# Loading the first graph's rows by partition halves and interleaving its transposes with the weight product

## What was changed

- x of the first graph: four transfers instead of two. Each half (tiles 0, 1 and tiles 2, 3) is cut by partitions, 0 to 63 on SyncE's queue and 64 to 127 on ScalarE's; tiles 0, 1 go first on both.
- The columns of the query bias, key bias and mask come by a transfer of their own (128 rows of 48 bytes), behind x on ScalarE's queue; wq keeps only the bias column that M0 needs.
- The later loads of SyncE's queue (value weights, the second graph's x and so on) wait for two tiles' statistics instead of four.
- VectorE: statistics of the first half as they were, then statistics of the second, then the small bias product, and only then the rest for each half. ScalarE normalises one tile of each half.
- The transposes of a half write a bank of their own (tiles side by side, both blocks of columns), and the relu splits work by half, not by block.
- TensorE: transposes of half 0, one late warm-up, the bias matmuls, M0 block 0, transposes of half 1, M0 block 1, the last bias product, then the projection, which now waits for both halves.

```diff
+        hT_half = [ps[:, BANK_TR + half, :].rearrange("p (k i) -> p k i", k=KD) for half in range(2)]
...
-            sp.dma_start(x_in[0][:, X_PARTS[1]], x_rows[0][:, X_PARTS[1]]).then_inc(x_landed[0][1], DMA)
+            for half, tiles in enumerate(X_PARTS):
+                sp.dma_start(x_in[0][0:P // 2, tiles], x_rows[0][0:P // 2, tiles]).then_inc(x_landed[0][half], DMA)
             sp.wait_ge(const_ready, 3)
-            sp.dma_start(wq_sb[:], wq_cols).then_inc(wq_landed, DMA)
-            sp.wait_ge(stats1, T)
+            sp.dma_start(wq_sb[:], wq_bqs).then_inc(wq_landed, DMA)
+            sp.wait_ge(stats1, T // 2)
             sp.dma_start(wvT_sb[:], wvT.rearrange("(p k) d -> p k d", p=P)).then_inc(wv_landed, DMA)
             sp.dma_start(x_in[1][:], x_rows[1]).then_inc(x_landed[1][0], DMA)
...
-            nc.scalar.dma_start(x_in[0][:, X_PARTS[0]], x_rows[0][:, X_PARTS[0]]).then_inc(x_landed[0][0], DMA)
+            for half, tiles in enumerate(X_PARTS):
+                nc.scalar.dma_start(x_in[0][P // 2:P, tiles], x_rows[0][P // 2:P, tiles]).then_inc(x_landed[0][half], DMA)
+            nc.scalar.dma_start(cols_sb[:], cols).then_inc(cols_landed, DMA)
...
-            normalise1(first, TILES1[3])
-            for k in range(KD):
+            normalise_first(1, 1)
+            hT_high_half(0)
+            normalise_first(3, 2)
+            m0_high(0)
+            hT_high_half(1)
+            m0_high(1)
...
+            dve.wait_ge(x_landed[0][0], 2 * DMA)
+            stats(first, 0)
+            stats(first, 1)
+            moments1_half(0)
+            variance1_half(0)
+            dve.wait_ge(x_landed[0][1], 2 * DMA)
+            stats(first, 2)
+            stats(first, 3)
+            dve.wait_ge(cols_landed, DMA)
+            nc.vector.tensor_tensor(bqbk_1[:], bk_col[:, 1:2], bq_col[:, 1:2], ALU.mult).then_inc(bqbk_ready, 1)
...
+            dve.wait_ge(rstd1_half, 1)
+            dve.wait_ge(mean1_ready, 1)
+            first_nmr(1)
+            normalise_first(0)
+            moments1_half(1)
+            variance1_half(1)
+            dve.wait_ge(rstd1_half, 2)
+            dve.wait_ge(mean1_ready, 2)
+            first_nmr(3)
+            normalise_first(2)
+            hT_low_half(0)
+            m0_low(0)
+            hT_low_half(1)
+            m0_low(1)
...
             warm_up(WARM_UPS)
-            pe.wait_ge(var1_half, 1)
-            warm_up(LATE_WARM_UPS)
...
+            pe.wait_ge(const_ready, 3)
+            transpose_first_half(0)
+            warm_up(LATE_WARM_UPS)
+            pe.wait_ge(bqbk_ready, 2)
+            nc.tensor.matmul(ps[:, BANK_BIAS, KD:KD + 1], ones[:], bqbk_col[:], start=True, stop=True)
+            pe.wait_ge(cols_landed, DMA)
             pe.wait_ge(wq_landed, DMA)
             score_bias(0)
             pe.wait_ge(wk_landed, DMA)
-            for k in range(KD):
-                accumulate(ps[:, BANK_M0 + k, 0:D + 1],
-                           [(wk_rows[:, q, k * P:(k + 1) * P], wq_bq[:, q]) for q in range(KD)]).then_inc(m0_psum, 1)
-            pe.wait_ge(const_ready, 3)
-            transpose_first_h()
-            score_bias(1)
...
+            m0_block(0)
+            transpose_first_half(1)
+            m0_block(1)
+            score_bias(1).then_inc(bias_psum, 1)
+
+            def project_first_s():
+                (hh, hl), bank = hT[0], BANK_SPROJ[0]
+                pe.wait_ge(hTh_ready, 2)
+                for q in range(KD):
+                    pe.wait_ge(m0_ready, q + 1)
+                    for k in range(KD):
+                        cols = slice(k * P, (k + 1) * P)
+                        accumulate(ps[:, bank + k], [(M0h[:, q, cols], hh[:, q]), (M0l[:, q, cols], hh[:, q])],
+                                   begins=q == 0, ends=False)
+                pe.wait_ge(hTl_ready, 2)
...
```

More of the change, by code:

```diff
@@ L27, in count, with graph_layers_kernel @@
         return self.number * per + k
-def graph_layers_kernel(nc, x, adj, adjT, nodemask, wq_cols, wk, wvT, bv, wqkT, wv1, out):
+def graph_layers_kernel(nc, x, adj, adjT, nodemask, cols, wq_bqs, wk, wvT, bv, wqkT, wv1, out):
     B, N, D = x.shape
@@ L34, in graph_layers_kernel @@
     VC = D + 2
-    C_BK = KD * (D + 1)
-    C_MASK = C_BK + KD
+    C_BQ, C_BK, C_MASK = 0, KD, 2 * KD
     INV_SCALE = 1.0 / float(D) ** 0.5
-    WARM_UPS, LATE_WARM_UPS = 13, 2
-    assert T == 4 and KD == 2 and B == 2 and wq_cols.shape[1] == C_MASK + B * T
+    WARM_UPS, LATE_WARM_UPS = 13, 1
+    assert T == 4 and KD == 2 and B == 2 and cols.shape[1] == C_MASK + B * T and wq_bqs.shape[1] == KD * (D + 1)
     x_rows = x.rearrange("b (p t) d -> b p t d", p=P)
@@ L83, in graph_layers_kernel @@
         ident, ones, neg_half = sb("ident", [P, P]), sb("ones", [P, P]), sb("neg_half", [P, T])
-        wk_sb, wq_sb = sb("wk_sb", [P, KD * D]), sb("wq_sb", [P, C_MASK + B * T])
+        wk_sb, wq_sb = sb("wk_sb", [P, KD * D]), sb("wq_sb", [P, KD * (D + 1)])
+        cols_sb = sb("cols_sb", [P, C_MASK + B * T])
         wk_rows = wk_sb[:].rearrange("p (k d) -> p k d", k=KD)
-        wq_bq = wq_sb[:, 0:C_BK].rearrange("p (k d) -> p k d", k=KD)
-        bk_col, mask_col = wq_sb[:, C_BK:C_MASK], wq_sb[:, C_MASK:C_MASK + B * T]
+        wq_bq = wq_sb[:].rearrange("p (k d) -> p k d", k=KD)
+        bq_col, bk_col = cols_sb[:, C_BQ:C_BQ + KD], cols_sb[:, C_BK:C_BK + KD]
+        mask_col = cols_sb[:, C_MASK:C_MASK + B * T]
         mask_scaled = sb("mask_scaled", [P, B, T])
@@ L134, in graph_layers_kernel @@
         mask_landed = [sem(f"mask_landed{i}") for i in range(B)]
+        cols_landed = sem("cols_landed")
         wq_landed, wk_landed, wqk_landed = sem("wq_landed"), sem("wk_landed"), sem("wqk_landed")
@@ L169, in graph_layers_kernel @@
         y_by_pool, y_by_dve, stored = sem("y_by_pool"), sem("y_by_dve"), sem("stored")
-        X_PARTS, HALVES, TILES1 = (slice(0, 2), slice(2, 4)), (1, 0), (2, 3, 0, 1)
-        DVE_XN1 = T - 1
+        X_PARTS = slice(0, 2), slice(2, 4)
+        HALF_COLS = slice(0, 2 * P), slice(2 * P, 4 * P)
+        DVE_XN1 = T // 2
         ACT_XN2 = T // 2
@@ L244, in _ @@
                                     pattern=[[-1, P]], channel_multiplier=1).then_inc(const_ready, 1)
-            for half, part in enumerate(HALVES):
-                power_half(half, X_PARTS[part])
+            for half, tiles in enumerate(X_PARTS):
+                power_half(half, tiles)
             power(ve1, rstd1, var1, 1, rstd1_ready)
@@ L265, in _, with normalise1_second @@
         def _(act):
-            def normalise1(n, t):
-                act.wait_ge(nmr1_ready, n.count(1, 1))
-                nc.scalar.activation(xn[:, t], x_in[n.number][:, t], ACT.Identity, bias=nmr1[:, t:t + 1],
+            def normalise1_second(t):
+                act.wait_ge(nmr1_ready, 3)
+                nc.scalar.activation(xn[:, t], x_in[1][:, t], ACT.Identity, bias=nmr1[:, t:t + 1],
                                      scale=rstd1[:, t:t + 1]).then_inc(xn_by_act, 1)
@@ L275, in normalise2, with hT_high_half @@
                                          scale=rstd2[:, t:t + 1]).then_inc(xn2_by_act, 1)
+            def hT_high_half(half):
+                act.wait_ge(hT_psum, half + 1)
+                cols = HALF_COLS[half]
+                nc.scalar.activation(hT[0][0][:, :, cols], hT_half[half], ACT.Relu
+                                     ).then_inc(hTh_ready, 1)
             def hT_high(n, k):
@@ L321, in softmax_v, with normalise_first, m0_high @@
                                      ).then_inc(sv_ready, 1)
-            nc.scalar.dma_start(x_in[0][:, X_PARTS[0]], x_rows[0][:, X_PARTS[0]]).then_inc(x_landed[0][0], DMA)
+            for half, tiles in enumerate(X_PARTS):
+                nc.scalar.dma_start(x_in[0][P // 2:P, tiles], x_rows[0][P // 2:P, tiles]).then_inc(x_landed[0][half], DMA)
+            nc.scalar.dma_start(cols_sb[:], cols).then_inc(cols_landed, DMA)
             act.wait_ge(const_ready, 3)
             nc.scalar.dma_start(wk_sb[:], wk).then_inc(wk_landed, DMA)
-            normalise1(first, TILES1[3])
-            for k in range(KD):
+            def normalise_first(t, nmr_done):
+                act.wait_ge(nmr1_ready, nmr_done)
+                nc.scalar.activation(xn[:, t], x_in[0][:, t], ACT.Identity, bias=nmr1[:, t:t + 1],
+                                     scale=rstd1[:, t:t + 1]).then_inc(xn_by_act, 1)
+            def m0_high(k):
                 act.wait_ge(m0_psum, k + 1)
                 nc.scalar.activation(M0h[:, k], ps[:, BANK_M0 + k, 0:D], ACT.Identity).then_inc(m0h_ready, 1)
-            hT_high(first, 0)
-            hT_high(first, 1)
+            normalise_first(1, 1)
[4 more added lines that the diff above has]
+            m0_high(1)
             act.wait_ge(wv_landed, DMA)
@@ L340, in _ @@
             nc.scalar.activation(wqkh[:], wqkT_sb[:], ACT.Identity).then_inc(wqkh_ready, 1)
-            normalise1(second, 0)
+            normalise1_second(0)
             v_high(first, 0)
```

(90 more changed lines are left out.)

## The computation

```python
h = jnp.maximum(_layernorm(x, axis=-1), 0.0)          # x: (16, 512, 256) f32
# layer 0: biases Wq_b, Wk_b, Wv_b are not zero
query = jnp.einsum('bnd,od->bno', h, Wq_w) + Wq_b
keyt  = jnp.einsum('bnd,od->bno', h, Wk_w) + Wk_b
value = jnp.einsum('bnd,od->bno', h, Wv_w) + Wv_b
weight = adj * jnp.exp(jnp.einsum('bqd,bkd->bqk', query, keyt))
weight = weight / jnp.sum(weight, axis=2, keepdims=True)
x = x + jnp.einsum('bqk,bkd->bqd', weight, value)
h = jnp.maximum(_layernorm(x, axis=-1), 0.0)
# layer 1
q, k = jnp.split(h @ Wqk, 2, axis=-1)
w = mask / sqrt(256) * jnp.einsum('bid,bid->bi', q, jnp.einsum('bij,bjd->bid', adj, k * mask[:, :, None]))
x = x + jax.nn.softmax(w, axis=1)[:, :, None] * (h @ Wv)
```

## Baseline

| what | us |
|---|---|
| time, median of 3 runs | 78.38 (78.13 to 78.91) |
| the profiled execution: its time / span of its slowest core | 78.31 / 76.5 |
| spans of the 8 cores | 75.5 to 76.5 |
| TensorE busy, VectorE busy, ScalarE busy, GpSimd busy | 72.1, 57.0, 32.3, 23.8 |
| x (first graph) issued on both queues / first read by VectorE | 0.74 / 5.14 |
| power of the first half / of the second half on GpSimd (start, duration) | 6.64, 0.71 / 8.02, 0.89 |
| last normalised tile of the first graph on ScalarE (start, duration) | 9.14, 0.60 |
| second graph's x issued / landed after | 7.68 / 6.4 |
| part of the chain that ended last: from 21.67 to 73.69, all but 0.05 us is TensorE | |

### Profiler output for the unedited kernel

One profiled execution on the slowest core, in us unless ns is written; L12 is line 12 of the kernel. 1 busy time (PEld: TensorE's weight loads), 2 busy tenths in 40 slices (PEclk: granted clock), 3 DMA queues, 4 the chain that ended last, 5 costly groups with the idle time before them and its releaser, 6 DMA issues.

```text
span 76.5 us, 1223 instructions; the slowest of 8 cores (75.5 to 76.5 us)
## 1 busy us (share of the span) xinstructions
PE 72.1 (94%) x432; PEld 63.7 (83%) x432; DVE 57.0 (74%) x171; ACT 32.3 (42%) x62; POOL 23.8 (31%) x27
## 2 busy tenths in 40 slices
PE   4999999999899999999999999999999999999950
PEld 4997888996588899999978889998888788899940
DVE  0039869679899936999886999498988978984460
ACT  0600284658999709002569885000055051405400
POOL 4003400050299200000589999400600000126400
PEclk9999999999999999999999999999999999999999
DMA  0693089897899999900000000000000000000563
GB/s 0 194 218 140 4 242 278 285 358 142 74 152 341 293 366 412 402 21 9 0 0 0 4 0 0 0 0 0 0 0 9 0 0 0 0 4 0 206 224 118
DMA packets 3174, 8.60 MB, mean 112 GB/s; under 512 B 352, under 2 KB 992, under 8 KB 2784
## 3 DMA queue, kind: packets, MB, share of 16 engines
q1 hardware_dynamic: 2880, 8.00, 35.6%
q10 hardware_dynamic: 288, 0.52, 2.5%
HBM read 7.48 MB, written 1.05 MB: 111 GB/s over the span
## 4 chain that ended last, share of the span: by engine, by line
PE 69%; issue 10%; DMA 6%; DVE 4%; ACT 4%; POOL 2%; POOLq 0%
PE ps L674 65%; DMA x_in<-x 6%; PE ps L681 4%; ACT xn L268 3%; DVE st L395 2%; POOL rstd L216 1%; ACT vh L289 1%; POOL rstd L220 1%; DVE x L664 1%; DVE ve L408 0%; DVE mom L400 0%; DVE mom L405 0%; DVE nmr L422 0%; PE ps L846 0%; PE ps L842 0%
## 5 line engine op out<-in xcount | busy, mean ns | idle before, releaser
L216 POOL TENSOR_TENSOR rstd<-ve,neg_half 128x4 f32<-128x4 f32 x3 | 3.5, 1179 | 24.1 <-DVE ve L408 24.1
L232 POOL TENSOR_TENSOR adj_in<-adj_in,mask_all 128x512 f32<-128x512 f32 x8 | 10.1, 1297 | 1.0 <-DVE xn L428 1.0
L674 PE MATMUL ps<-vl,Ph 128*128 128x256 f32 x32 | 7.9, 281 | 0.0
L674 PE MATMUL ps<-vh,Ph 128*128 128x258 f32 x32 | 7.9, 282 | 0.0
L851 PE MATMUL ps<-ones 128*128 128x128 f32 x30 | 6.2, 391 | 1.1 <-POOL ones L239 1.0
L237 POOL TENSOR_TENSOR x<-sv,x 128x256 f32<-128x256 f32 x4 | 3.0, 744 | 13.6 <-ACT sv L320 13.5
L851 PEld LDWEIGHTS ps<-ones 128*128 128x128 f32 x30 | 5.8, 298 | 1.3 <-POOL ones L239 1.0
L395 DVE BATCH_NORM_STATS2 st<-x_in 128x6 f32<-128x256 f32 x8 | 2.9, 416 | 4.8 <-DMA x_in<-x 4.8
L674 PE MATMUL ps<-hTh,sTh 128*128 128x512 f32 x16 | 6.5, 405 | 0.0
L466 DVE TENSOR_TENSOR ps<-ps,adjT_in 128x512 f32<-128x512 f32 x8 | 5.4, 694 | 1.3 <-ACT ps L294 1.3
L674 PE MATMUL ps<-hTl,sTh 128*128 128x512 f32 x16 | 6.3, 396 | 0.0
(11 more groups left out here) (149 smaller groups left out, 201.6 us busy)
## 6 DMA issues: line engine op xcount, KB each, us to landing
adj_in<-adj SPq DMA_DIRECT2D x2, 1024.0 KB, 17.9
adjT_in<-adjT SPq DMA_DIRECT2D x2, 512.0 KB, 9.7
adjT_in<-adjT SPq DMA_DIRECT2D x1, 1024.0 KB, 18.1
x_in<-x SPq DMA_DIRECT2D x1, 512.0 KB, 6.4
wqkT_sb<-wqkT SPq DMA_DIRECT2D x1, 512.0 KB, 7.4
mask_all<-nodemask SPq DMA_DIRECT2D x2, 256.0 KB, 15.6
out<-x SPq DMA_DIRECT2D x2, 256.0 KB, 2.4
out<-x SPq DMA_DIRECT2D x4, 128.0 KB, 2.0
```

What stands on the lines that cost most here:

```text
L216: nc.gpsimd.tensor_tensor(rstd[:], ve[:], neg_half[:], ALU.pow).then_inc(rstd_sem, 1)
L232: nc.gpsimd.tensor_tensor(adj_t, adj_t, mask_all[n.number][:], ALU.mult).then_inc(adjm_ready, 1)
L674: mm = nc.tensor.matmul(out_ap, stationary, moving, start=begins and i == 0, stop=ends and i == len(pairs) - 1)
```

## Forecast, written ahead of the run

The prediction took TensorE to bound the kernel, almost without a break from 21.67 to 73.69 us. Stalls removed (0.67 us) less a later projection (0.3 us) gave about 0.35 us net, so 78.0 us, range 77.2 to 79.1 us.

## On the chip

The kernel now needs 6.7% more time.

The changed kernel takes 84.15 us (median of 6 runs, 83.22 to 84.91) against 78.57 us of the kernel before, a ratio of 1.067 (95% interval 1.060 to 1.075). It is 5.6 us slower. The prediction was 78.0 us. The profiled execution of the changed kernel took 83.22 us and is the shortest of the six.

A forecast was written before the change was run, and what follows sets the result against it.

The forecast's parts named there:

- First half of x about 0.9 us earlier, at 4.2 us: First graph's load: tiles 0 and 1, first on both queues, land about 0.9 us before the 5.14 us of before.
- The rest of the chain to the first transposes: First graph, from landing at 4.2 us: statistics, moments and variance, small bias product, normalising; transposes start at about 7.6 us.
- Then the same 4 us of work, with a late warm-up of 0.3 us: TensorE before the projection: bias products, M0 and eight transposes still take 4 us, a 0.3 us late warm-up behind the start.
- The projection 0.3 us later, at 11.6 us: First graph on TensorE: projection begins at about 11.6 us instead of 11.31 us, costing 0.3 us.
- Two stalls behind it, 0.67 us, go away: TensorE after the projection: earlier second-graph x removes 0.24 us at first scores and 0.43 us before transposes at 20.57 us.
- The rival: an idle stretch throws TensorE back, 79.7 us: Gap between warm-ups and first transposes: pre-projection work takes about 2 us longer, 79.7 us; slower by over 1% had 0.19.

## Review

### Why the prediction was wrong

**The main cause.** TensorE stood idle for 1.8 to 4.2 us between its warm-ups and the first transposes (4.09 us on the slowest core). Its clock fell from 2.4 to 1.2 GHz on every core, and the roughly 4 us of work before the projection (bias products, M0, transposes) took 6.5 us. Nothing but 15 more warm-up products took the changed kernel from 84.15 to 80.72 us, with the clock at 0.996 to 1.000 on every core of the profiled execution: 3.4 of the 5.6 us lost. The Trainium skill, "TensorE: Matmul & The Clock Gate", Part 1, has the throttled state as the default, and says that "activity releases the throttle"; the trace agrees in that the granted clock reads 0.50 only behind idle stretches; for the very start it reads 1.00, and there only weight loads of 333 ns speak for a lower clock.

**The rest** is lateness that a full clock does not cure. The first half of x was there at 4.15 us, but with x cut in four pieces its second half was read only at 7.43 us and the bias columns at 9.14 us, and VectorE's order put the small product of those columns ahead of all normalising. With x in two transfers by tiles as before and 20 warm-ups instead of 13, the kernel took 78.87 us, 0.7% above the kernel before. The two causes are not simply added: the lateness is also what makes the gap so long. With x in two transfers by tiles and the 13 warm-ups kept, it took 82.12 us; with x in four pieces and the small bias product moved behind the normalising, 82.03 us.

Step by step:

- *First half of x about 0.9 us earlier, at 4.2 us.* The 4.2 us are right (4.00 to 4.46 us over the cores), but earlier only for half of them. In the kernel before, cores 1, 3, 4 and 7 read x from 4.92 to 5.16 us, and they gained 0.7 to 1.0 us. Cores 0, 2, 5 and 6 had read it from 3.93 to 4.12 us already and gained nothing; core 0, the slowest of the changed kernel, went from 3.97 to 4.15 us (its line of before, columns start, duration, engine, line, what, idle before):

```profile
3.97 0.75 DVE L395 BATCH_NORM_STATS2 st<-x_in 128x6 f32<-128x256 f32 x2 [3.01 <-DMA x_in<-x]
```
- *The rest of the chain to the first transposes (statistics of both halves, bias product, normalising) adds up to 7.6 us.* This step failed. It took the second half and the columns to be there whenever VectorE came to them, which puts two waits at nothing; they were 1.79 and 0.96 us late, and the transposes started at 10.41 us, 2.8 us off. The work in the chain was sized well: with x in two transfers, where nothing waited, it took 3.3 us from the first reading of x to the transposes on all eight cores, and the sum had 3.4 us. The columns took 6.9 us to land for 6 KB. The small transfer itself is not what makes the second half late: with the columns sent inside the transfer of the query weights the second half was still read at 7.04 to 7.39 us on four cores (82.71 us in all), while with x in two transfers the same small transfer landed in 3.2 to 4.2 us.
- *Then the same 4 us of work, with a late warm-up of 0.3 us.* This is the other step that failed: the sum has it at the full clock. There it is right, 3.90 us with 15 more warm-ups (the 0.3 us are named, but not added, and were not needed); as it ran it took 6.50 us on the slowest core, and 5.57 to 7.22 us over all cores.
- *The projection 0.3 us later, at 11.6 us.* Wrong by 5.3 us: 16.91 us. Where the data came early and the clock held, it was right: 11.4 to 11.5 us on four cores of the run with x in two transfers and 13 warm-ups.
- *Two stalls behind it, 0.67 us, go away.* Right for the core it was read from: from projection to the end of the second graph's transposes 9.59 us instead of 10.36 us, 0.77 us less. But in the kernel before only that core, core 4, waited for the second graph's x; five of the others already took the shortest time from the projection to these transposes (8.6 us, against 9.26 us on core 4). As they had spans of up to 76.0 us beside its 76.5 us, the kernel could gain some 0.5 us at most from it. And on the slowest core of the changed kernel a projection 5.6 us later would have given the data time in any case. No core of any run with the changed loads waited there, those with the projection at 11.4 us included.
- *The rival: an idle stretch throws TensorE back, 79.7 us.* The mechanism was the right one, but it was given as an unlikely case with one term too small and one missing. The slower work cost 2.6 us on the slowest core (1.7 to 3.3 us over all cores), 2 us had been put down, part of it as hidden; none was. The missing term is 2.8 us of late data, which came before the slow work and made the gap that slowed it. The prediction had itself computed a gap of over a microsecond, on one core and with every transfer in time; the time of this program is that of the worst of eight cores.

**The fallen clock, shown in reverse.** In the kernel before, TensorE was held until the first normalised tile and its two late warm-ups were left out, nothing else. Four cores, idle for 1.00 to 1.29 us, kept their clock and a span of 76.2 to 76.4 us; the other four, idle for 1.62 to 2.19 us, lost it and took 78.3 to 78.5 us. So neither the new order nor the new transfers are needed for the loss, only the gap.

**What stays open.** Why the later pieces are late. On the slowest core the DMA engines moved 2 GB/s between 4 and 5 us, right after the first pieces, but a lull stands in the kernel before as well (46 GB/s, half a microsecond long). Four transfers instead of two, the cut by partitions and the sharing of each half between both queues came together, and no run here parts them. Open too is what decides on a given core whether an idle stretch of 1.6 to 2.9 us costs the clock.

### What to carry to other kernels

Before moving work that fills a wait of TensorE, read what the engine will do there instead, on the core where data comes last: here filler that waits for nothing held the clock, and work that waits for a longer chain does not replace it. When a transfer is cut to have its first part early, the order of the consumers decides: the time is set by the last piece that stands ahead in their order, here 6 KB of columns that the normalising behind them does not read. And in a program timed by its slowest core, a condition that holds on half of the cores is as good as not held.

### What the runs showed that was not expected

- A clock that fell stayed down long after the work had come back. On the slowest core of the changed kernel TensorE was busy again from 10.4 us and the windows show 0.50 until some time after 15 us; in the old kernel with the hold, core 1 was busy from 8.4 us and had its clock back between 12 and 13 us.
- The clock can fall when the work has already come back. On core 5 of the old kernel with the hold, TensorE was idle from 6.91 to 8.53 us and then busy without a break, yet the clock read 1.00 until past 10 us and only then 0.50 (columns: stretch in us, its length, busy time and instructions of TensorE, its weight loads, VectorE, ScalarE, GpSimd, then granted clock, DMA share, GB/s):

```profile
9.00:10.00 1.00, 1.00 (x7) 0.89 (x7) 0.65 (x4) 0.60 (x1) 0.00 (x0) 1.00 0.33 33
10.00:11.00 1.00, 1.00 (x5) 0.79 (x4) 0.42 (x1) 0.38 (x1) 0.00 (x0) 0.63 1.01 289
```

- Idle time alone does not tell whether the clock falls. With x in two transfers by tiles and 13 warm-ups, core 1 was idle for 2.89 us and kept 1.00, while core 3 lost it after 1.67 us (first transposes of core 1, then of core 3):

```profile
8.43 0.63 PE L736 MATMUL ps<-ident,xn 128*128 128x128 f32 x4 [2.89 <-ACT xn L341]
8.39 0.63 PE L736 MATMUL ps<-ident,xn 128*128 128x128 f32 x4 [1.67 <-ACT xn L341]
```

So the length of the idle time is a risk to be kept small, not a switch that these runs could locate.
- The clock column seems not to show a low clock at the very start. On the slowest core of the changed kernel it reads 1.00 from 0 to 8 us, and yet most of the warm-ups' weight loads took 333 ns. That is the longest that loads of the same size take in the half-rate stretch later (first the warm-ups, then loads of the later stretch; least, median and most in ns, first and last start in us; the 188 ns are at 1.00, behind 16 us):

```profile
L884 PEld LDWEIGHTS ps<-ones x28: 192/333/338, 1.0 to 11.3; 128*128 128x128 f32 x28
L721 PEld LDWEIGHTS ps<-cols_sb,wq_sb x8: 188/262/333, 11.9 to 16.8; 128*128 128x128 f32 x8
```

- The 6 KB transfer of columns took 6.9 us on the slowest core, as long as wk's 256 KB behind it (6.9 us), and 4.1 us on core 7 with x in two transfers by tiles, where a 256 KB half of x took 4.2 to 4.4 us. Its size does not explain it. The Trainium skill, "DMA: Bandwidth & Descriptors", section "Measured (HBM→SBUF, 128 partitions, SWDGE, issued from GpSimd)", calls transfers under 64 KB descriptor-dominated; it measured transfers issued from GpSimd, and these are issued from ScalarE. The 4.1 us here, close to the 4.2 us of a transfer of 256 KB, agree with a cost that hardly depends on bytes. What makes 6.9 us of it with more and smaller pieces of x ahead is the open question above.
- The second half of x was late by very different amounts on cores that ran the same program side by side: VectorE waited 0 us on cores 2 and 6 and 2.16 us on core 7.
